# Layer kernel, start of the expert stage: each expert's first chunk ahead of all second chunks, with its own wait on the scatter; the weights split on GpSimd; the convolution kernel's placing and spectrum moved in among the first two chunks

### What is the reference?

```python
xn = _layernorm(x)                               # 4096 tokens of 128
# convolution: kernel K from the state parameters, product in the frequency domain
V = jnp.exp(dtA[:, :, None] * l[None, None, :])
K = 2.0 * jnp.real(jnp.einsum('hn,hnl->hl', Ct, V))
y = jnp.fft.irfft(jnp.fft.rfft(xn, n=n, axis=1) * jnp.fft.rfft(K, n=n, axis=1).T[None], n=n, axis=1)[:, :length]
# mixture of experts, 2 of 8 for each token
top_v, top_i = jax.lax.top_k(jnp.einsum('bsd,ed->bse', xn, Wg), 2)
hidden = jax.nn.silu(h1) * h2                    # h1, h2: xn times W1[e], W2[e], 341 wide
expert_out = jnp.einsum('bseh,edh->bsed', hidden, W3)
x = x + attn + jnp.einsum('bsed,bse->bsd', expert_out, gating)
```

### What was edited?

Five things are changed together.

1. **Chunk order.** Chunks 0 to 7 are the first chunks of experts 0 to 7; the further chunks of all experts follow from 8 on. The slot of a row is computed accordingly (more DVE operations in the routing, which moves ahead of the gate weights). For chunks 0 to 7 the expert is a constant, so SP reads no register for it.
2. **Waits.** The scatter has 8 blocks in place of 4. Each of the loads of chunks 0 to 7 waits for its own `first_blocks[q]`; chunk 8 waits for all 8.
3. **Weights.** POOL makes both parts (`tensor_copy`, `tensor_tensor` on 128x768) for all 8 experts into `w0_parts`, ahead of the scatter. This buffer lies where the tables of powers go, so `doublings(0)` waits until all 8 stores have landed (`w0_stored`). The zero fill is interleaved with the weight loads.
4. **PE's order.** Chunk 0 is turned between the placing and the spectrum products, and these stand among the `up` of chunk 0.
5. **DVE's order.** `spectrum_sums` is split in four, one of them before the tables. No product step is taken before the chunks; each turn takes 7.

```diff
-PER_CHUNK, EARLY = 6, 12
+PER_CHUNK = 7
-BLOCKS = 4
+BLOCKS = 8
...
+        tables = tmp("tables", [P, E * J0 * 4 * P])
+        w0_parts = tables[:].bitcast(F32R).rearrange("p (e j i w) -> p e j i w", e=E, j=J0, i=2)
...
@@ sync
             for e in range(2):
                 w0_load(e)
             sp.wait_ge(blank_done, 1)
+            for e in range(2, E):
+                blanks(2 * (e - 2))
+                w0_load(e)
             for e in range(E):
                 sp.wait_ge(w0_lo_done, e + 1)
-                sp.dma_start(w0_split[e], wc[:, e % 2].bitcast(F32)).then_inc(w0_stored[e % 2], 16)
-                if e + 2 < E:
-                    w0_load(e + 2)
+                sp.dma_start(w0_split[e], w0_parts[:, e].bitcast(F32)).then_inc(w0_stored, 16)
...
             def x_load(q, s):
+                if isinstance(q, int) and q < E:
+                    sp.wait_ge(blocks_done, sp.value_load(first_blocks[0:1, q:q + 1], min_val=1, max_val=BLOCKS))
+                elif is_at(q, 0, E, 0):
+                    sp.wait_ge(blocks_done, BLOCKS)
@@ gpsimd
+            for e in range(E):
+                raw = wraw[:, e % 2].rearrange("p (j w) -> p j w", j=J0)
+                pool.wait_ge(wraw_in[e % 2], 16 * (e // 2 + 1))
+                nc.gpsimd.tensor_copy(w0_parts[:, e, :, 0], raw).then_inc(w0_hi_done, 1)
+                pool.wait_ge(w0_hi_done, e + 1)
+                nc.gpsimd.tensor_tensor(w0_parts[:, e, :, 1], raw, w0_parts[:, e, :, 0].bitcast(F32), ALU.subtract
+                                        ).then_inc(w0_lo_done, 1)
...
-            pool.wait_ge(slots_done, 3)
             pool.wait_ge(xn_ready, G)
+            pool.wait_ge(slots_done, 1)
@@ vector
             angles()
-            w0_low(0)
-            w0_low(1)
+            v = step.mark(nc.vector.memset(place[:], 0.0))
+            spectrum_sums(0, 0)
...
             base_powers()
+            dve.wait_ge(w0_stored, 16 * E)
             doublings(0)
-            w0_low(2)
-            w0_low(3)
             doublings(1)
-            for e in range(4, E):
-                w0_low(e)
+            spectrum_sums(0, 1)
+            spectrum_sums(1, 0)
+            spectrum_sums(1, 1)
...
+            input_low(0, 0)
             khat_sums(0)
+            hidden(0, 0, 0)
+            input_low(1, 1)
+            hidden(0, 0, 1)
             khat_sums(1)
...
             khat_parts()
-            hidden(0, 0, 0)
-            hidden(0, 0, 1)
-            for i in range(EARLY // 3):
-                product(i)
```

More of the change, by code:

```diff
@@ L35 @@
 SURE_CHUNKS = 3 + 2 * MIN_PAIRS
+BLANKS = -(-NC // 2)
+KHAT_BANK = (4, 7, 5, 4)
+PLACE_BANK = (7, 5)
 assert NC % 2 == 1
@@ L298, in program @@
         w0_lo_done = sem("w0_lo_done")
-        w0_stored = [sem(f"w0_stored{i}") for i in range(2)]
+        w0_stored = sem("w0_stored")
         ws_in = sem("ws_in")
@@ new lines, in _ @@
+            later = step.mark(ts(rank, rank_in, float(W), None, ALU.is_ge))
+            need(v)
+            v = step.mark(ts(R_(0), R_(0), MAGIC, MAGIC, add, sub))
+            need(v)
+            v = step.mark(ts(R_(0), R_(0), -1.0, 0.0, add, ALU.max))
+            need(v)
+            v = step.mark(tt(pick, R_(0).unsqueeze(1).broadcast_to((P, E, E)), upto, mul))
+            need(v)
+            v = step.mark(nc.vector.reduce_sum(R_(1), pick, AX.X))
+            need(v)
+            v = step.mark(stt(R_(2), R_(1), -1.0, R_(0), add, sub))
@@ new lines, in _ @@
+            need(v)
+            v = step.mark(tt(R_(2), R_(2), rev, add))
+            need(v)
+            need(later)
+            v = step.mark(tt(rank, rank, R_(2).unsqueeze(1).broadcast_to((P, T, E)), mul))
+            need(v)
+            v = step.mark(tt(rank, rank, revb, sub))
+            need(v)
+            v = step.mark(stt(rank, rank, float(W), rank_in, mul, add))
+            need(v)
+            step.mark(tt(oh1, oh1, rank, mul))
+            v = step.mark(tt(oh2, oh2, rank, mul))
@@ new lines, in _ @@
+            v2 = step.mark(tt(done, count_up[:, 0:NC - E].unsqueeze(2).broadcast_to((P, NC - E, E)),
+                              R_(1).unsqueeze(1).broadcast_to((P, NC - E, E)), ALU.is_ge))
+            need(v)
+            v = step.mark(nc.vector.reduce_sum(R_(0), reach.rearrange("p b e -> p e b"), AX.X))
+            need(v3)
+            v3 = step.mark(ts(R_(3)[:, 0:1], R_(3)[:, 0:1], MAGIC, MAGIC, add, sub))
+            need(v2)
+            v2 = step.mark(nc.vector.reduce_sum(expert_f[:], done, AX.X))
```

256 lines of the change are left out of this document (112 added, 144 removed).

### What does the profiler show before the change?

How to read it: one execution, slowest core, us unless ns; L and a number is a source line. 1 busy time by engine, 2 the same in 40 slices (tenths; PEclk the granted TensorE clock), 3 DMA queues, 4 the chain that set the end, 5 groups by cost and what they waited for, 6 DMA issues and landing times.

```text
span 820.2 us, 11626 instructions
## 1 busy us (share of the span) xinstructions
PE 757.8 (92%) x3893; PEld 615.2 (75%) x3893; DVE 658.9 (80%) x1558; ACT 550.4 (67%) x939; POOL 146.5 (18%) x138
## 2 busy tenths in 40 slices
PE   6956366999999998999999999999999999999998
PEld 6624255888888645868788878887888887999997
DVE  7699767899937689998799889976777778877775
ACT  5833123344434368898999899889999997665663
POOL 0067775000000254643044000000000000000000
PEclk9978659899999999999999999999999999999999
DMA  8834582689876512413033112211211210000000
GB/s 251 347 104 137 185 285 90 200 250 289 291 223 195 163 40 70 86 54 89 15 102 81 40 38 59 47 43 44 55 45 49 52 27 0 14 14 20 14 20 27
DMA packets 81274, 85.15 MB, mean 104 GB/s; under 512 B 7361, under 2 KB 59841, under 8 KB 80961
## 3 DMA queue, kind: packets, MB, share of 16 engines
q1 hardware_dynamic: 77120, 76.04, 31.3%
q0 software_dynamic: 4096, 8.40, 3.5%
HBM read 59.12 MB, written 25.30 MB: 103 GB/s over the span
## 4 chain that ended last, share of the span: by engine, by line
PE 75%; POOL 9%; DVE 8%; issue 4%; ACT 3%; DMA 1%; SPq 0%; DVEq 0%; POOLq 0%
PE ps L1829 19%; PE ps L1831 18%; PE ps L1830 18%; POOL x_slots L643 9%; PE ps L1948 6%; PE ps L2024 3%; PE ps L2171 3%; DVE hid_lo L1755 2%; PE ps L1842 1%; PE ps L1927 1%; PE ps L2198 1%; PE ps L1869 1%; PE ps L1848 1%; DVE xn L1436 1%; ACT L880 1%
## 5 line engine op out<-in xcount | busy, mean ns | idle before, releaser
L1755 DVE TENSOR_TENSOR hid_lo<-hid,hid_hi 128x512 fp32r<-128x512 f32 x256 | 175.3, 686 | 52.1 <-ACT hid_hi L881 49.5
L880 ACT ACTIVATE hid<-ps,b_sb 128x512 f32<-128x512 f32 x256 | 177.7, 694 | 36.7 <-PE ps L1831 18.8
L881 ACT ACTIVATE hid_hi<-ps,b_sb 128x512 fp32r<-128x512 f32 x256 | 176.0, 688 | 0.0
L1829 PE MATMUL ps<-hid_hi,w_lo 128*128 128x512 f32 x256 | 102.1, 399 | 5.4 <-DVE hid_lo L1755 5.2
L1829 PE MATMUL ps<-xt_hi,w_lo 128*128 128x512 f32 x256 | 102.4, 400 | 1.5 <-DVE xn L1428 1.5
L1831 PE MATMUL ps<-xt_hi,w_hi 128*128 128x512 f32 x256 | 99.9, 390 | 0.0
L1831 PE MATMUL ps<-hid_hi,w_hi 128*128 128x512 f32 x256 | 99.8, 390 | 0.0
L1830 PE MATMUL ps<-xt_lo,w_hi 128*128 128x512 f32 x256 | 99.8, 390 | 0.0
L1830 PE MATMUL ps<-hid_lo,w_hi 128*128 128x512 f32 x256 | 99.8, 390 | 0.0
L792 ACT ACTIVATE act<-ps 128x512 f32<-128x512 f32 (+1 forms) x57 | 34.0, 596 | 81.6 <-PE ps L1831 81.6
L643 POOL DMA_INDIRECT x_slots<-xn,slot x64 | 71.4, 1115 | 62.6 <-DVE expert_of L1158 43.4
(11 more groups left out here) (337 smaller groups left out, 1543.9 us busy)
## 6 DMA issues: line engine op xcount, KB each, us to landing
gate_row<-gates_dram SPq DMA_DIRECT2D x64, 256.0 KB, 4.8
wc<-w_split SPq DMA_DIRECT2D x57, 256.0 KB, 3.7
w_split<-wc SPq DMA_DIRECT2D x8, 768.0 KB, 4.1
x_slots<-prod SPq DMA_DIRECT2D x11, 512.0 KB, 9.7
xc<-x_slots SPq DMA_DIRECT2D x19, 256.0 KB, 4.3
y_slots<-yo SPq DMA_DIRECT2D x19, 256.0 KB, 4.1
wst<-w SPq DMA_DIRECT2D x16, 256.0 KB, 4.7
wd<-w SPq DMA_DIRECT2D x19, 192.0 KB, 3.1
```

The source lines that it names most:

```text
L880: nc.scalar.activation(hid1[:, u % 4], ps[:, u % 4], ACT.Gelu_apprx_tanh, bias=b1_sb[:, u:u + 1])
L881: nc.scalar.activation(hid1_hi[:, u % 4], ps[:, u % 4], ACT.Gelu_apprx_tanh, bias=b1_sb[:, u:u + 1]).then_inc(hid1_done, 1)
L1755: tt(hid1_lo[:, u % 4], hid1[:, u % 4], hid1_hi[:, u % 4].bitcast(F32), sub).then_inc(hid1_lo_done, 1)
L1829: mm(dst, a_lo, b_hi, start=first, stop=False)
```

### How fast was the old version?

| | us |
|---|---|
| median of 3 runs (lowest, highest) | 822.56 (822.08, 825.98) |
| span of the profiled execution | 820.2 |
| PE, DVE, ACT, POOL busy | 757.8, 658.9, 550.4, 146.5 |

### What did the forecast say?

The prediction took POOL's scatter chain, up to chunk 1's third `up`, and then a full PE as the bound. Span 820.2 - 11.9 (earlier mark) + 0.8 (seventh step) = 809.1, with 2.36 to the median 811.5 us; range 805.0 to 818.0.

### Faster or slower?

The kernel now needs 1.7% less time.

| | before | after |
|---|---|---|
| median of the runs, us | 822.32 (821.93 to 825.98, 4 runs) | 809.29 (808.11 to 813.92, 4 runs) |
| ratio, 95% interval | 1 | 0.9834, 0.9813 to 0.9856 |
| span of the profiled execution, us | 820.2 | 806.5 |
| mark: chunk 1's third `up`, us | 150.31 | 136.60 |

The account below looks back on a forecast made before the run.

Parts of the forecast that it names:

- POOL's split: POOL's copy and subtraction ahead of the scatter: 2.7 us an expert, bounds 1.8 and 5.1, all done at 49.4.
- The start of the scatter: First scatter on POOL at 49.5, 3.5 us later than before, with bounds 44 and 56.
- the routing isn't late: DVE's routing, which released the scatter at 45.95 before, gets some 2 us more operations and doesn't delay the scatter.
- the first rival: DVE and POOL block each other between 20 and 49 us; first product about 4 us later, 815 us, chance 0.2.
- Chunk 0's wait: SP's load of chunk 0 waits for the 5th scatter block, goes at 113.7 and lands at 116.5.
- That block is signalled after 44 scatters: The 5th eighth of the scatter walk is signalled after 44 scatters, taken as 64.1 us from the scatter's start.
- The chain to the kernel spectrum: DVE's tables start near 60 and end at 94.6; PE's products of them, placing and copies end about 111.7, hidden.
- The 5 us of cover: DVE's chain to the kernel spectrum ends 5 us ahead of chunk 0's landing, so it is hidden.
- PE from chunk 0's landing: From chunk 0's landing to chunk 1's third `up`: 21.9 us, starting at the low clock; mark at 138.4.
- The idle of 5 us: PE idles 5 us or more before chunk 0's landing, so turning and first products start at the low clock level.
- The wait for `hid`: PE waits about 1.5 us before chunk 1's second `up`, as DVE is late with chunk 0's last `hid`.
- Seven steps in each chunk: One more DVE step per chunk loses 0.8 us over the ten chunks written out; bounds 0 and 3.

Follow-up runs that it names:

- traffic run: The changed kernel with 16 extra 384 KB loads that nothing reads, issued by SP while the scatter runs; 825.7 us (one run).
- write-only run: The changed kernel with POOL's weight split replaced by three fills that read nothing, so experts compute with zero weights; 804.4 us, ratio 0.9755.
- raw in place: The changed kernel with raw weights loaded straight to their low part's place, ACT copying high parts and DVE subtracting in place of POOL; 804.4 us, ratio 0.9765.
- three highs on ACT: The changed kernel with ACT instead of POOL making the high weight parts of experts 4, 5 and 6; 811.2 us, ratio 0.9844.
- eight-step run: The changed kernel with eight product steps in each chunk instead of seven; 817.0 us, ratio 0.9912.
- placing with fill: The changed kernel with one unread 128x128 matmul behind each of the 16 placing matmuls on PE; 832.6 us, ratio 1.0115.

### Why was the prediction right, point by point?

The sum came out 2.2 us above the median and 2.6 above the profiled span, and the path it took there was partly another.

- *POOL's split.* Forecast 2.7 us an expert, end at 49.4; measured 0.84 and 1.82, 2.66 together, end at 48.65. Right, raw loads of 5.0 included.
- *The start of the scatter.* Forecast 49.5, measured 53.94. The step that failed is "the routing isn't late": POOL's splits hold DVE up, the slots are written at 52.78 instead of 43.78. 4.4 us on the bad side; this is the first rival's mechanism, which had chance 0.2, though its time (815) didn't come.
- *Chunk 0's wait.* "That block is signalled after 44 scatters" was wrong. The load went at 110.10, 2.3 us after the start of the 40th scatter (107.79), the block's last: the signal goes when the block has landed, and didn't stand behind four further scatters. The row of before didn't bear the count out either: its load went at 119.60, and the 52nd scatter started only at 120.03. The prediction reckoned with 1.42 us a scatter instead of looking for the 52nd; 119.60 is when the block's last, the 48th (114.97), had landed, after 4.6. From first to 40th it was 53.85 (56.9 before). Together the load came 3.6 us sooner than forecast.
- *The chain to the kernel spectrum.* Tables forecast to end at 94.6, measured 104.1 (the last at 103.43 for 0.69), k_t's second copy at 117.4 against 111.7. The 5 us of cover forecast for this chain are gone and it is the binding one, by 3.5 us over the load, as the traffic run shows. The write-only run shows the cause, POOL's reading, and its price, 6 to 7 us; in raw in place, without POOL's split, the tables start 4.7 us sooner with DVE's own splits among them.
- *PE from chunk 0's landing.* Forecast 21.9 us, at a low clock first; measured 136.60 - 116.27 = 20.3, at the high one in the profiled execution. In the trace with three highs on ACT, where the clock was low, it was 142.48 - 119.77 = 22.7, with products of 6.1 instead of 3.7. The idle of 5 us that was to bring the low level wasn't there: the turning follows the placing at once. Where the level is low, it fell during the placing. So the level was right for some executions (812.2, by its mean granted clock of 0.964, is likely one), but for another reason, and wrong for others; that it differs from execution to execution I hadn't seen, though the three times of before (822.1 to 826.0) allowed it.
- *The wait for `hid`.* Forecast 1.5, measured 1.41.
- *Seven steps in each chunk.* Forecast 0.8 us lost, measured none (chunks of 7.24), and the eight-step run shows that it is the last that fits.
- *The waits for blocks* carry the gain, as forecast: without them 837.9.

That the number was close owes something to opposite errors. Of the tables' 9.5 us, 3.8 came back between tables and k_t (the placing took 4.98 at the high clock against 9.4, the matmuls before it 0.6 more), and the other 5.7 lay in the cover, as the first product was forecast at 117.4, behind chunk 0's turning, and started at 117.49; the scatter's late start of 4.4 us was more than made up by the block's real count (5.0 us) and the quicker walk (3.0). PE turned chunk 0 at 116.27, where the forecast had its landing at 116.5. That these two meet is luck: the start of the scatter was missed by 4.4 us and the end of the tables by 9.5.

### What carries over to other kernels?

Work that moves to POOL is paid on DVE where both run: list DVE's operations with two SBUF inputs in that stretch, and price up to one POOL operation of delay for each that meets one, above all on the way to an index that others wait for. Before choosing an engine for a split, look at what its buffers tie together; loading to the final place freed the loads, the blanks and the stores and was worth more than the engine. When the executions of one kernel spread, read the granted clock of the stretch ahead of the critical matmuls before comparing single traces.

### What did the runs show of the hardware that I had not expected?

- The clock falls under a busy PE. The 16 placing matmuls use 32 rows. In 13 of the 14 traces of this case the clock was high as they began; in 9 of these it fell 0.9 to 3.6 us into them, in 4 it was still high at their end after 4.98 us, and in none did it rise while they ran, not even in the 23 us left of the placing with fill. In the eleven traces in which the products began at the low level it rose again 2 to 5 us into the full matmuls of the products. What the chip looks at there stays open, and so does a placing with full matmuls, which wasn't tried.
- A DVE operation held by POOL lasts until POOL's has ended: 0.23 became 1.88, 0.42 became 1.99; POOL's own subtraction stayed within 5% (1.80 to 1.89).
- A fill on POOL holds TENSOR_SCALAR (0.18 became 1.26) and not TENSOR_TENSOR (0.42).
- Matmuls of 32 and of 128 rows in turn, at the high level: 0.60 and 0.42 us each, against 0.31 for the thin ones in a row (4.98 / 16) and 0.22 for the full ones (an estimate: half of the 0.44 of the 256-column fills).
